# Late tiles of the second graph convolution: three split passes in units of 2048 columns instead of exact fp32 matmuls

## The edit

The tiles of the late stage are loaded in 148 units of 2048 columns (1 MB, six slots) in place of halves of 4096. All but the first lagging tile (four units) are split: ScalarE casts a unit to its upper part, VectorE subtracts that from the unit in place, and TensorE makes three passes, two with the upper part and one with the lower. The second layer's inputs for column groups 4 to 7 are split in the same way and loaded in two parts. The neighbours' weights are applied by ScalarE (32 multiplications of 128 columns per group) instead of VectorE; VectorE adds the four rows in two additions, and TensorE adds the turned sum into the product's place in PSUM. Row statistics come from `bn_stats` and `bn_aggr`; ScalarE applies the scale and shift. Loops of the late stage are unrolled, and the dense layer alternates between two places in PSUM.

```diff
+    LAGGED = EARLY * SUPERS - BEHIND
+    RAW_SLOTS, UPPER_SLOTS = 6, 4
+    UNITS_OF = PER // 2
+    SPLIT_TILES = (0, 1, 2, 3)
+    UNITS = [(i, EARLY * SUPERS - LAGGED + i - (EARLY - 1) * SUPERS, EARLY - 1, k, i > 0)
+             for i in range(LAGGED) for k in range(UNITS_OF)]
+    UNITS += [(LAGGED + g, g, EARLY + j, k, j in SPLIT_TILES)
+              for g in range(SUPERS) for j in range(LATE) for k in range(UNITS_OF)]
...
 @block.sync
-            with sp.Fori(BEHIND % SUPERS, SUPERS) as ii:
-                m = ii + (PROD2 + (EARLY - 1) * SUPERS)
-                for h in range(2):
-                    late_half(m, ii, EARLY - 1, h, m % 2)
-            store_group(SUPERS - 1)
...
+            def load_unit(u):
+                q, ii, gg, k, split = UNITS[u]
+                if u >= RAW_SLOTS:
+                    sp.wait_ge(s_udone, u - RAW_SLOTS + 1)
...
+                sp.dma_start(unit_raw[u % RAW_SLOTS][:, :], source.rearrange("a p n -> p (a n)")
+                             ).then_inc(s_unit[u % RAW_SLOTS], 16)
...
+            for u in range(RAW_SLOTS, len(UNITS)):
+                if u == 11:
+                    store_group(SUPERS - 1)
+                if u == 13:
+                    sp.wait_ge(s_y2st, 16 * SUPERS)
+                    load_late(SUPERS - 1, SUPERS)
+                    load_x(1)
+                g, k = group_unit(u)
+                if g >= 2 and k == 2:
+                    store(g - 2)
+                    load_x(g)
+                load_unit(u)
 @block.gpsimd
             for g in range(SUPERS):
                 if g >= 2:
-                    pool.wait_ge(s_nsum, g - 1)
+                    pool.wait_ge(s_turn, g - 1)
...
 @block.scalar
+            def upper_unit(u):
+                n = SPLIT_NO[u]
+                act.wait_ge(s_unit[u % RAW_SLOTS], (u // RAW_SLOTS + 1) * 16)
...
+                    act.wait_ge(s_uused, n - UPPER_SLOTS + 1)
+                    act.wait_ge(s_ulow, n - UPPER_SLOTS + 1)
+                nc.scalar.copy(unit_upper[n % UPPER_SLOTS][:, :], unit_raw[u % RAW_SLOTS][:, :]).then_inc(s_uup, 1)
...
+            for u in range(len(UNITS)):
...
+                if u in SPLIT_NO:
+                    upper_unit(u)
...
+                g, k = group_unit(u)
+                if g >= 0:
+                    at_n = (k if g > 0 else k - 3) * 3
+                    if 0 <= at_n < PER * K:
+                        weight(g, at_n, at_n + 3)
+                if g >= 1 and k == 9:
+                    norm_root(g - 1)
+                if g >= 1 and k == 11:
+                    normalize(g - 1)
 @block.vector
+            def lower_unit(u):
+                n = SPLIT_NO[u]
+                dve.wait_ge(s_uup, n + 1)
+                nc.vector.tensor_tensor(unit_lower[u % RAW_SLOTS][:, :], unit_raw[u % RAW_SLOTS][:, :],
+                                        unit_upper[n % UPPER_SLOTS][:, :].bitcast(fp32), ALU.subtract).then_inc(s_ulow, 1)
...
+            def totals(g):
+                dve.wait_ge(s_turn, g + 1)
...
+            for u in range(len(UNITS)):
+                if u in SPLIT_NO:
+                    lower_unit(u)
...
+                if g >= 0 and k == 12:
+                    pair_near(g)
+                if g >= 0 and k == 13:
+                    sum_near(g)
+                if g >= 1:
+                    if k == 1:
+                        add_b2(g - 1)
+                    if k == 3:
+                        totals(g - 1)
+                    if k == 6:
+                        rows_of(g - 1)
+                    if k == 7:
+                        half_stats(g - 1)
...
 @block.tensor
-            with pe.Fori(2, SUPERS) as ii:
-                late_products(ii, True)
+            def upper_passes(u):
+                n, gg = SPLIT_NO[u], UNITS[u][2]
+                first = place_free(u)
+                pe.wait_ge(s_uup, n + 1)
...
+                unit_pass(u, y_h, unit_upper[n % UPPER_SLOTS], first, False)
+                unit_pass(u, y_l, unit_upper[n % UPPER_SLOTS], False, False).then_inc(s_uused, 1)
+            def lower_pass(u):
+                pe.wait_ge(s_ulow, SPLIT_NO[u] + 1)
+                unit_pass(u, y2_parts(u)[0], unit_lower[u % RAW_SLOTS], False,
+                          UNITS[u][0] < LAGGED and UNITS[u][3] == UNITS_OF - 1).then_inc(s_udone, 1)
             def turn(g):
                 pe.wait_ge(s_nsum, g + 1)
...
+                    last = nc.tensor.matmul(prod_ps[:, at_ps:at_ps + P], gathered[g % 2][:, 0, b * F:(b + 1) * F],
+                                            ident[:, :], start=False, stop=b % (PER // 2) == PER // 2 - 1)
...
+            for u in range(len(UNITS)):
+                if u not in SPLIT_NO:
+                    raw_unit(u)
+                else:
+                    reach = UNITS_OF + UPPER_SLOTS if u == UNITS_OF else u + 2
+                    for v in range(max(u, ahead), min(reach, len(UNITS))):
...
+                        upper_passes(v)
+                        ahead = v + 1
+                    lower_pass(u)
+                g, k = group_unit(u)
+                if g >= 0 and k == GROUP_UNITS - 1:
+                    turn(g)
+                if g >= 1 and k == 1:
+                    dense(g - 1)
```

More of the change, by code:

```diff
@@ L45, in resnorm_graph_kernel, with group_unit @@
     PROD2 = LOW + HIGH
-    TILE_OF = TILES1 - LOW
-    TILE_LATE = TILE_OF - BEHIND
+    LAGGED = EARLY * SUPERS - BEHIND
[6 more added lines that the diff above has]
+              for g in range(SUPERS) for j in range(LATE) for k in range(UNITS_OF)]
+    SPLIT_UNITS = [u for u, unit in enumerate(UNITS) if unit[4]]
+    SPLIT_NO = {u: n for n, u in enumerate(SPLIT_UNITS)}
+    GROUP_UNITS = LATE * UNITS_OF
+    LAG_UNITS = LAGGED * UNITS_OF
+    def group_unit(u):
+        return (u - LAG_UNITS) // GROUP_UNITS, (u - LAG_UNITS) % GROUP_UNITS
+    Y2_SPLIT_AT = {min(6 + 2 * j, LAG_UNITS - 8 + j) if j < LATE - 1 else LAG_UNITS - 6: j for j in SPLIT_TILES}
+    Y2_SPLIT_NO = {j: n for n, (u, j) in enumerate(sorted(Y2_SPLIT_AT.items()))}
     def first_reading():
@@ L154, in resnorm_graph_kernel @@
         conv2_t = at("conv2_t", E + ROWS, [P, N])
[L155 to L159, removed]
+        y2_late = at("y2_late", D + LATE * SB * WORD, [P, LATE * SB])
+        y2_late_l = at("y2_late_l", D + LATE * SB * WORD, [P, LATE * SB], fp32r)
+        y2_late_h = at("y2_late_h", D, [P, LATE * SB], fp32r)
+        y2_lagged = at("y2_lagged", E + (HCOLS + 2 * SB) * WORD, [P, SB])
+        total_t = at("total_t", E + (HCOLS + 2 * SB) * WORD, [P, SB])
+        row_out = at("row_out", E + (HCOLS + 3 * SB) * WORD, [P, SB])
+        gathered = [at(f"gathered{i}", B + i * PER * K * F * WORD, [P, K, PER * F]) for i in range(2)]
+        raw_at_unit = [E, *(C + i * 2 * SB * WORD for i in range(4)), E + 2 * SB * WORD]
+        unit_raw = [at(f"unit_raw{i}", raw_at_unit[i], [P, 2 * SB]) for i in range(RAW_SLOTS)]
+        unit_lower = [at(f"unit_lower{i}", raw_at_unit[i], [P, 2 * SB], fp32r) for i in range(RAW_SLOTS)]
+        unit_upper = [at(f"unit_upper{i}", A + i * 2 * SB * WORD, [P, 2 * SB], fp32r) for i in range(UPPER_SLOTS)]
+        halves = at("halves", 6 * ROWS, [P, PER, 6])
+        mean_var = at("mean_var", 6 * ROWS + PER * 6 * WORD, [P, PER, 2])
         y2_h = at("y2_h", 6 * ROWS, [P, 2, HALF * F], fp32r)
@@ L221, in resnorm_graph_kernel @@
         rows_ps = score_ps[0:BLOCKS, BANK:BANK + P]
-        turned_ps = score_ps[:, 0:SB]
-        dense_ps = score_ps[:, SB:2 * SB]
+        dense_ps = [score_ps[:, i * SB:(i + 1) * SB] for i in range(2)]
         s_const = sem("const_landed")
@@ L284, in resnorm_graph_kernel @@
         s_gath = [sem("gathered_even"), sem("gathered_odd")]
+        s_unit = [sem(f"late_unit{i}_landed") for i in range(RAW_SLOTS)]
+        s_uup = sem("late_upper_units_ready")
+        s_uused = sem("late_upper_units_multiplied")
+        s_ulow = sem("late_lower_units_ready")
+        s_udone = sem("late_units_done")
+        s_y2lh = sem("y2_late_upper_parts_ready")
+        s_y2ll = sem("y2_late_lower_parts_ready")
         s_wgt = sem("gathered_weighted")
+        s_nhalf = sem("near_pairs_added")
         s_nsum = sem("near_sums_ready")
         s_turn = sem("near_sums_turned")
-        s_tot = sem("totals_ready")
         s_dense = sem("dense_in_psum")
-        s_norm = sem("norm_steps")
-        s_var = sem("variances_summed")
+        s_xb = sem("x_and_b2_added")
+        s_rows = sem("rows_before_norm")
+        s_half_stats = sem("half_row_stats")
+        s_stats = sem("row_stats")
+        s_eps = sem("variances_ready")
         s_nroot = sem("norm_roots_ready")
+        s_scale = sem("norm_scales_ready")
+        s_shift = sem("norm_shifts_ready")
         s_done = sem("rows_done")
@@ L435, in store, with load_late, load_x @@
+            def load_late(first, last):
+                sp.dma_start(y2_late[:, (first - EARLY) * SB:(last - EARLY) * SB].rearrange("p (s b f) -> p s b f", f=F, b=PER),
```

(234 more changed lines are left out.)

102 lines of the change are left out of this document (9 added, 93 removed).

## The computation

```python
def lap_mul(A, x):
    d = 1.0 / sqrt(sum(A, axis=-1))
    return d[:, None] * (A @ (d[:, None] * x))
z = leaky_relu(lap_mul(adj, x) @ W1 + b1, 0.1)
d2 = maximum(sq[:, None] + sq[None, :] - 2.0 * (z @ z.T), 0.0)      # sq = sum(z * z, axis=-1)
S = exp(-sqrt(d2 + 1e-10) / 2.0)
S = where(rank within the row < 4, S, 0.0)                            # the 4 nearest rows of each
out = layernorm(x + lap_mul(S + adj, x) @ W2 + b2)
```

## Where the time went without the edit

| | before |
|---|---|
| time, median of 3 runs | 2861.67 us (2859.34 to 2866.44) |
| profiled execution: its own time | 2858.2 us |
| profiled execution: span | 2856.4 us |
| TensorE (PE) busy | 2597.3 us, 91% |
| VectorE (DVE) busy | 2234.7 us, 78% |
| ScalarE (ACT) busy | 1036.2 us, 36% |
| GpSimd (POOL) busy | 819.5 us, 29% |
| DMA, mean over the span | 246 GB/s, 702.75 MB |

### One profiled run, no edit

How to read it: one execution, slowest core, us unless ns; L and a number is a source line. 1 busy time by engine, 2 the same in 40 slices (tenths; PEclk the granted TensorE clock), 3 DMA queues, 4 the chain that set the end, 5 groups by cost and what they waited for, 6 DMA issues and landing times.

```text
span 2856.4 us, 24561 instructions
## 1 busy us (share of the span) xinstructions
PE 2597.3 (91%) x9688; PEld 1611.9 (56%) x9688; DVE 2234.7 (78%) x868; ACT 1036.2 (36%) x1173; POOL 819.5 (29%) x710
## 2 busy tenths in 40 slices
PE   0579798999999996779999999999999899999998
PEld 0234344444778874556777777777777644444443
DVE  6888888887778876999999999999999912553344
ACT  0000000000656654446666666676767500000000
POOL 0000000000000000004555655565555407775500
PEclk9999999999999998999999999999999999999999
DMA  9899999997989960003343434344343489999983
GB/s 403 371 422 390 402 385 399 395 396 288 357 315 368 380 262 9 1 0 126 111 131 113 133 116 127 111 126 124 111 131 120 134 328 393 358 351 340 342 330 144
DMA packets 96498, 702.75 MB, mean 246 GB/s; under 512 B 12828, under 2 KB 26188, under 8 KB 63116
## 3 DMA queue, kind: packets, MB, share of 16 engines
q1 hardware_dynamic: 86892, 680.13, 63.1%
q0 software_dynamic: 9504, 21.22, 2.3%
HBM read 692.83 MB, written 8.47 MB: 246 GB/s over the span
## 4 chain that ended last, share of the span: by engine, by line
PE 65%; ACT 2%; DMA 1%; DVE 1%; issue 0%; SPq 0%; POOL 0%; DVEq 0%
PE score_ps L1086 27%; PE prod_ps L962 17%; PE prod_ps L1114 10%; PE prod_ps L1037 6%; PE score_ps L1079 3%; ACT scores_even L630 1%; ACT scores_odd L630 1%; DMA late_ring<-adj_tiles 1%; PE score_ps L1152 1%; PE score_ps L1143 1%; DMA y_rows<-x_y 0%; PE score_ps L1019 0%; PE score_ps L1028 0%; SPq L433 0%; DVE lower_ring L748 0%
## 5 line engine op out<-in xcount | busy, mean ns | idle before, releaser
L485 POOL TENSOR_TENSOR lower_quarters<-quarters,upper_piece 128x512 fp32r<-128x512 f32 x416 | 530.4, 1297 | 416.6 <-ACT upper_piece L604 416.6
L962 PE MATMUL prod_ps<-late_ring,y_late 128*128 128x512 f32 x1024 | 442.0, 593 | 3.1 <-DMA late_ring<-adj_tiles 3.1
L962 PE MATMUL prod_ps<-ring,y 128*128 128x512 f32 x672 | 312.8, 625 | 55.2 <-DMA ring<-adj_tiles 54.1
L1086 PE MATMUL score_ps<-z_h 128*128 128x512 f32 x1024 | 347.8, 421 | 0.0
L630 ACT COPY scores_even<-score_ps 128x1024 f32<-128x1024 f32 x256 | 259.8, 1015 | 219.9 <-PE score_ps L1086 219.9
L630 ACT COPY scores_odd<-score_ps 128x1024 f32<-128x1024 f32 x256 | 259.7, 1015 | 210.7 <-PE score_ps L1086 210.7
L671 DVE TENSOR_TENSOR half_sum<-ring 128x4096 f32<-128x4096 f32 x57 | 252.2, 4425 | 101.5 <-DMA ring<-adj_tiles 101.5
L962 PEld LDWEIGHTS prod_ps<-late_ring,y_late 128*128 128x128 f32 x1024 | 193.9, 191 | 241.1 <-issue 239.2
L1086 PE MATMUL score_ps<-z_l,z_h 128*128 128x512 f32 x1024 | 321.7, 396 | 0.0
L1086 PE MATMUL score_ps<-z_h,z_l 128*128 128x512 f32 x1024 | 316.4, 390 | 0.0
L806 DVE MAX8 top<-scores_odd 128x8 f32<-128x8192 f32 x32 | 278.2, 8695 | 29.8 <-ACT scores_odd L630 29.6
(11 more groups left out here) (113 smaller groups left out, 2867.4 us busy)
## 6 DMA issues: line engine op xcount, KB each, us to landing
ring<-adj_tiles SPq DMA_DIRECT2D x170, 2048.0 KB
late_ring<-adj_tiles SPq DMA_DIRECT2D x76, 2048.0 KB
quarters<-adj_tiles SPq DMA_DIRECT2D x208, 512.0 KB, 4.0
park<-adj_tiles SPq DMA_DIRECT2D x14, 2048.0 KB
x_y<-x_part SPq DMA_DIRECT2D x12, 512.0 KB, 4.0
y<-x_part SPq DMA_DIRECT2D x8, 512.0 KB, 10.7
work<-d_row POOLq DMA_DIRECT2D x8, 512.0 KB, 8.7
y_rows<-x_y SPq DMA_DIRECT2D x8, 512.0 KB, 5.4
```

Source lines behind the costliest of these rows:

```text
L485: nc.gpsimd.tensor_tensor(lower_quarters[:, b, at_c], quarters[:, b, at_c], upper_pieces[i % UP][:, :].bitcast(fp32), ALU.subtract).then_i ...
L962: last = nc.tensor.matmul(place(c * BANK), stationary(b), moving(b * SB + c * BANK), start=start and b == 0, stop=stop and b == HALF - 1)
L1086: last = nc.tensor.matmul(score_ps[:, n % 4 * BANK:(n % 4 + 1) * BANK], still[:, t * P:(t + 1) * P], moving[:, n * BANK:(n + 1) * BANK], s ...
```

## Timing with the edit

Run time went up by 1.6%.

The changed kernel takes 2906.1 us, median of 4 runs (2901.57 to 2917.34), against 2860.51 us for the kernel before, now with a fourth run (2856.71 to 2866.44): ratio 1.0164, interval 1.0147 to 1.0182. It is slower by 46 us, 1.6%.

What follows compares the result with a forecast made beforehand. The prediction took TensorE as the late stage's limit, then three engines and transfers nearly level at 53 to 54 us per group: 2861.7 - 40 (eight groups) - 22 (lagging tiles) = 2800 us, range 2772 to 2836 us.

Steps and rivals of the forecast that it cites:

- the list of what limits a group: Late stage, per group: three engines and the transfers stand within 10 us of each other, giving 53 to 54 us.
- TensorE (44 us): Late-stage group: 64 x 3 split passes at 0.21 us are 40.3 us, 44 us with the rest.
- ScalarE (40): Late-stage group: 16 casts at 1.908 us are 30.5 us, plus 40 small operations, about 40 us.
- VectorE (47): Late-stage group: 36.6 us of subtractions plus about 10 us of sums and row statistics, 47 us.
- the transfers (50 us): Late-stage group: 16.8 MB of tiles, 2.1 MB of neighbours, 1 MB of x and output at 396 GB/s, 50 us.
- 36.6 us of subtractions: VectorE in each late-stage group: subtracts 16 units at 2.287 us each.
- Cast: ScalarE in each late-stage group: casts 16 units at 1.908 us, 30.5 us.
- the group without the hold-up: Late-stage group expected at 53 to 54 us instead of 58.5, saving 8 x 5 = 40 us.
- The way forecast for the other side: Handshake over few slots costs 3.9 us per unit: group 62 us, time about 2868 us; slower given 0.06.
- The gain ahead of the groups: Six lagging tiles before the first group, split and with second-layer inputs loaded earlier, should give about 22 us.

## Afterwards

### Why the prediction was wrong

The forecast was 2800 us, in a range of 2772 to 2836; measured were 2906.1 us, 46 us more than before.

**Main cause: GpSimd's gather issues, slowed by VectorE's new subtractions.** A group needs 32 indirect transfers, issued one by one. In the kernel before, an issue took 0.974 us and 0.30 us passed to the next: 32 x 1.27 = 41 us, hidden in a group of 58.5 us. In the changed kernel VectorE spends 16 x 2.3 us of each group on subtractions with two operands in SBUF, and an issue that starts during one waits for its end: of the 256 issues 131 start during a subtraction, and 130 of these end 0.81 to 0.90 us behind it. The mean issue rose to 1.692 us, and 32 x (1.69 + 0.30) = 64 us: this is the group's length, (2847.09 - 2462.86) / 6 = 64.0 us between the additions that take up the products of the first seven groups. With the same gathers, but a one-operand instruction of equal length (2286 ns) in place of the subtraction, an issue took 0.980 us, these additions lay (2742.01 - 2424.48) / 6 = 52.9 us apart, and the kernel took 2804.5 us: 101.6 us less.

The Trainium skill says in "SBUF — State Buffer", Who interferes with whom, that a VectorE instruction with two SBUF inputs contends with a GpSimd instruction that reads SBUF. This trace agrees, as far as a gather's issue counts as reading SBUF, where its row numbers lie, which no run here tests: 0.95 us for an issue beside an idle VectorE, 1.57 to 3.04 us for 130 of the 131 that start during a subtraction.

**The step that failed: the list of what limits a group.** The prediction set TensorE (44 us), ScalarE (40), VectorE (47) and the transfers (50 us) side by side and put GpSimd's issues at nothing without a reason; the gathers count in it by their bytes only. At the old duration of an issue that would have done no harm (41 us). But the prediction itself put 36.6 us of subtractions into each group's VectorE time, and beside these the issues took 64 us. The trace of the kernel before already held the sign, in an issue that began 0.2 us into an addition of two SBUF operands and another that began 0.2 us into an addition with one of them in PSUM:

```profile
2502.76 1.21 DVE L914 TENSOR_TENSOR x_y<-x_y,b 128x1024 f32<-128x1024 f32 x1
...
2502.97 1.81 POOL L520 DMA_INDIRECT gathered<-y_rows,top_at  x1 [0.30 <-issue]
...
2547.95 1.23 DVE L898 TENSOR_TENSOR late<-score_ps,conv_t 128x1024 f32<-128x1024 f32 x1 [0.51 <-PE score_ps L1143]
...
2548.17 0.95 POOL L520 DMA_INDIRECT gathered<-y_rows,top_at  x1 [0.30 <-issue]
```

The first issue took 1.81 us and ended 0.81 us behind the addition, the second took 0.95 us. Only 10 of the 256 issues there took longer than 1.3 us, so the mean stayed at 0.974 us.

**What held.** Cast (1903 ns against 1908) and subtraction (2298 against 2287) were sized rightly. So was the group without the hold-up, forecast at 53 to 54 us: 54.0 us with the rows fetched by ordinary transfers (2821.2 us in all), 52.9 us with the one-operand instruction (2804.5 us), with transfers busy 94 to 98% of the time. Not every term of it held: the transfers ran at 355 to 377 GB/s and not at the 396 that gave 50 us, and TensorE was busy for 47 to 50 us of a group and not 44. The way forecast for the other side was that the handshake (cast, subtraction and passes waiting for each other over a few slots) makes a group 62 us long. The 64 us measured come close to that number but not by that way: in those two runs the handshake is the same, apart from an upper slot being freed a little later in the second, and the groups took 53 to 54 us.

**The gain ahead of the groups was also missed.** The prediction took 22 us off ahead of the first group, for the six lagging tiles. TensorE's first product of the first group came at 2368.1 us, only 6 us earlier than before (2373.9). The products of the six tiles ran from 2279.1 to 2371.0 us, 92 us with a few passes of the first group among them, where they had taken 85 us (2285.7 to 2370.8): for 16 us of it TensorE waited for loads, casts, subtractions and one addition, waits that the forecast put at nothing. Then the first gathers, issued while VectorE already subtracted (1.91 us each in the mean), made TensorE wait 16.9 us after three units. With the one-operand instruction the first group was finished 38 us earlier than in the changed kernel (2424.5 against 2462.9 us), but only 6.5 us earlier than before. That this run's 2804.5 us lie so close to the 2800 us forecast is thus in part luck: up to the end of the first group some 20 us of the forecast gain were missing (6.5 of 22 + 5 us), while the other seven groups gave 46 us instead of 35, 13 of them in the last one.

**Where the 46 us came from**, by the start of the addition behind each group's product: the first group's came 32 us later than before (2462.86 against 2430.95 us), the next six groups took 384.2 instead of 351.0 us, 33 us more, and the last, whose gathers had been issued ahead, 41.8 instead of 58.5 us, 17 us less. That is 48 us; the spans differ by 47.6 us.

**What did not help.** Weighting the rows some 19 us later in ScalarE's queue left 2903.4 us. Cutting each subtraction into eight left 2910.5 us: the median issue fell from 1.90 to 1.035 us, but single issues waited up to 13.8 us. Not explained are the 17 us between the run with ordinary transfers and the one with the one-operand instruction, and what decides whether a gather passes between short subtractions.

### What to carry to other kernels

When work moves to VectorE, look at what GpSimd does in the same stretch, and count its issues, not only the bytes that they move: an engine that was hidden at 41 us became the limit at 64 us with no instruction of its own changed. Sort VectorE's instructions by how many operands they read from SBUF: here those with two held a gather's issue to their end, while a maximum, which reads one, of the same length did not, nor did an addition with one operand in PSUM. Such a hold-up can be looked up before the change: in the old trace compare the issues beside the one kind with those beside the other. When every other engine shows idle time and one shows only its issue gaps, that one sets the time, however small its share of the whole span (35% here).

### What the runs showed of the hardware

- A gather's issue of 128 rows takes 0.94 to 0.95 us beside an idle VectorE and mostly the same beside a maximum (mean 0.980 us in that run), and is followed by a gap of 0.30 us. If it starts during a subtraction of 2048 columns with both operands in SBUF, it ends 0.81 to 0.90 us behind that instruction's end (130 of 131 in the changed kernel, 3.04 us at most; the one that got through began 0.04 us behind the subtraction's start).
- Of two additions of 1024 columns in the kernel before, the one with both operands in SBUF held an issue for 1.81 us in all, the one with an operand in PSUM let it pass in 0.95 us.
- With the subtractions cut into pieces of 256 columns the median issue fell to 1.035 us, but single ones became far longer, up to 13.78 us, across trains of back-to-back instructions.
- Behind a wait of 16.86 us in the first group TensorE's granted clock was 0.50 (1.2 GHz) from 2396 to 2400 us and four matmuls took 2.08 us; from 2402 to 2420 us it was 1.00 (2.4 GHz), and four took 1.07 us. The mean over a group was 0.89, against 1.00 before. With TensorE idle for 13 us or more of such a group anyway, this is not likely to have set the time; no run shows it apart.
